# Second attention product with the operands' roles swapped, sums as a column, pairs transposed after normalising

### What is the reference?

```python
q_embed = jnp.stack([q_mag * jnp.cos(qp), q_mag * jnp.sin(qp)], axis=-1).reshape(B_, H, S_, 2 * D)
k_embed = jnp.stack([k_mag * jnp.cos(kp), k_mag * jnp.sin(kp)], axis=-1).reshape(B_, H, S_, 2 * D)
scores = jnp.einsum('bhsd,bhtd->bhst', q_embed, k_embed) / D ** 0.5
attn = jax.nn.softmax(scores, axis=-1)
out = jnp.einsum('bhst,bhtd->bhsd', attn, v)
out = out.transpose(0, 2, 1, 3).reshape(B_, S_, C)
return jnp.einsum('bsc,oc->bso', out, wo)
```

### Which lines change?

The second product swaps its operands. Each 128 x 128 piece of `pt` is now the stationary operand, and 65 columns move: the 64 columns of V of one head and one column of ones. A step has 8 such matmuls in place of 2 of 512 columns; queries are now on partitions, and each sum is a single column. VectorE copies 2 x 260 columns from PSUM, takes one reciprocal of 128 x 8, and multiplies with it broadcast into a bfloat16 tile `att` that holds both heads of the pair. When the second head is done, TensorE transposes the 8 pieces of `att` into a projection bank (`otr`), and VectorE copies them into `ai`. The transposes are put ahead of the next filling unit, in the last pair at step 6 of 16, and the very last behind two units of the coupling network.

```diff
@@ -20,6 +20,8 @@
 SQC = 1024
 QT = 512
 NCH = S // QT
+VD = D + 2
+VW = NP * VD
 
 
 C_B1, C_B2, C_B3, C_GB1, C_GB2, C_B4, C_GB3, C_AR, C_POPE, N_SM = 0, 8, 12, 14, 18, 20, 21, 22, 23, 31
@@ -76,7 +78,7 @@
         first = st[0] in ("qk", "v") and st[-1] == 0
         o.add(*st, bank=o.wbank() if first else None)
 
-    def pv(s, n, later, now):
+    def pv(s, n, turns):
         j, i = n // 64, n % 64
         key = (s, j, i // 32, i // 16 % 2, i % 16)
         if i % 16 == 0:
@@ -85,12 +87,22 @@
         o.add("pv", *key)
         if i % 16 == 15:
             o.add("evac", *key[:4])
-            for r in range(4):
-                later.append((now + 2 + 2 * r, ("rcp",) + key[:4] + (r,)))
-            later.append((now + 10, ("nmul",) + key[:4]))
+            if key[2]:
+                turns.append((s, j, key[3]))
 
     def attention(s):
-        later = []
+
+        turns = []
+
+        def turn():
+            o.add("otr", *turns.pop(0), bank=o.wbank())
+
+        def turn_then_put(st):
+
+            if turns and st[0] in ("qk", "v") and st[-1] == 0:
+                turn()
+            put(st)
+
         for j in range(NP):
             fills = []
             if j + 1 < NP:
@@ -143,10 +155,10 @@
                     if fills[pos][0] in ("qk", "v"):
                         given += 1
                         ahead += 1
-                    put(fills[pos])
+                    turn_then_put(fills[pos])
                     pos += 1
                 if n >= 2:
-                    pv(s, n - 2, later, n)
+                    pv(s, n - 2, turns)
                 for st in side.get(i, ()):
                     if st[0] == "ldu":
                         o.add(*st, bank=f"u{st[1] % 2}")
@@ -154,10 +166,8 @@
                         o.add(*st, bank=o.wbank())
                     else:
                         o.add(*st)
-                due = [st for t, st in later if t <= n]
-                later[:] = [(t, st) for t, st in later if t > n]
-                for st in due:
-                    o.add(*st)
+                if j == NP - 1 and i % 16 == 6 and turns:
+                    turn()
                 target = min(total, -(-total * (i + 1) // 60))
                 while given < target or (pos < len(fills) and fills[pos][0] not in ("qk", "v")):
                     if fills[pos][0] in ("qk", "v"):
@@ -166,16 +176,14 @@
                     if fills[pos][0] == "rope" and i % 16 in (14, 15, 0):
                         held.append(fills[pos])
                     else:
-                        put(fills[pos])
+                        turn_then_put(fills[pos])
                     pos += 1
                 while held and i % 16 not in (14, 15, 0):
                     put(held.pop(0))
             for st in held + fills[pos:]:
                 put(st)
         for n in (NP * 64 - 2, NP * 64 - 1):
-            pv(s, n, later, NP * 64)
-        for _, st in later:
-            o.add(*st)
+            pv(s, n, turns)
 
     def lnorm(s, tb):
         o.add("lnorm", s, tb)
@@ -315,6 +323,8 @@
 
         for ob in range(CK):
             unit("u", 0, ob)
+            if ob == 1:
+                o.add("otr", s, NP - 1, 1, bank=o.wbank())
             if ob == 4:
                 o.add("gca", s)
 
@@ -462,7 +472,8 @@
     w1t = R("w1t", "w", 0, CK * DM, BF16)
     pt = [R(f"pt{i}", "pt", i * 2 * K, SQC, BF16) for i in range(3)]
     xnb = [R(f"xnb{i}", "pt", i * 2 * K, DM, BF16) for i in range(2)]
-    stg, rec = R("stg", "pvs", 0, SQC, F32), R("rec", "pvs", 4 * K, SQC, F32)
+    att = [R(f"att{i}", "pvs", i * 2 * K, SQC, BF16) for i in range(2)]
+    stg, rec = R("stg", "pvs", 4 * K, TB // 2 * (D + 1), F32), R("rec", "pvs", 7 * K, TB // 2, F32)
     ut = [R(f"ut{i}", "u", i * 4 * K, DM, F32) for i in range(2)]
 
     ps_s = [nc.alloc_psum_tensor(f"ps_s{i}", [128, 1024], F32) for i in range(2)]
@@ -556,18 +567,29 @@
                     b, k = v_bank[(s, j // 4, blk)]
                     pe.wait_ge(sem[f"{b}_free"], k)
                 _, use = at("pvstart", s, j, hh, sq)
-                at_v = blk * 768 + j % 4 * 192 + hh * 64
+                at_v = blk * VW + (j % 4 * 2 + hh) * VD
                 for m in range(2):
                     if blk == 0:
                         free(f"pv{m}", use if m == 0 else use + pv1_off[s])
-                    mm = pe.matmul(ps_pv[m][:], V[j // 4][:, at_v:at_v + 128], pt[(n - 1) % 3][:, m * 512:(m + 1) * 512],
-                                   start=(blk == 0), stop=(blk == TB - 1))
+
+                    for t in range(4):
+                        mm = pe.matmul(ps_pv[m][:, t * (D + 1):(t + 1) * (D + 1)], pt[(n - 1) % 3][:, (4 * m + t) * 128:(4 * m + t + 1) * 128],
+                                       V[j // 4][:, at_v:at_v + D + 1], start=(blk == 0 and t == 0), stop=(blk == TB - 1), skip_group_check=True)
                     if blk == TB - 1 and m == 0:
                         mm.then_inc(sem["pv0_full"], 1)
                 if blk == TB - 1:
                     mm.then_inc(sem["pv1_full"], 1)
                 else:
                     mm.then_inc(sem["pv_done"], 1)
+            elif kind == "otr":
+                s, j, sq = key
+                bank, n = at(kind, *key)
+                pe.wait_ge(sem["norm_done"], nth("evac", s, j, 1, sq))
+                free(bank, n)
+                dst = pw(bank).bitcast(BF16)
+                for t in range(SQC // 128):
+                    mm = pe.transpose(dst[:, t * 128:(t + 1) * 128], att[sq][:, t * 128:(t + 1) * 128], ident[:])
+                mm.then_inc(sem[f"{bank}_full"], 1)
             elif kind == "gc1":
                 (s,) = key
                 bank, n = at(kind, *key)
@@ -662,7 +684,9 @@
                 if h == 0:
                     if tb == 0:
                         pe.wait_ge(sem["wo_ld"], 16 * (s + 1))
-                        pe.wait_ge(sem["nmul_done"], 2 * 4 * NP * (s + 1))
+                        for sq in range(2):
+                            b, k = at("otr", s, NP - 1, sq)
+                            pe.wait_ge(sem[f"{b}_free"], k)
                     free(bank, n)
                 for c in range(CK):
                     mm = pe.matmul(ps_s[tb % 2][:, h * 512:(h + 1) * 512], ai[c][:, tb * 128:(tb + 1) * 128],
@@ -914,26 +938,29 @@
                 s, j, hh, sq = key
                 n = nth(kind, *key)
                 _, use = at("pvstart", *key)
+                use = (use, use + pv1_off[s])
                 if n > 1:
-                    v.wait_ge(sem["nmul_done"], 2 * (n - 1))
-                v.wait_ge(sem["pv0_full"], use)
-                v.tensor_copy(stg[:, 0:512], ps_pv[0][:]).then_inc(sem["pv0_free"], 1)
-                v.wait_ge(sem["pv1_full"], use + pv1_off[s])
-                v.tensor_copy(stg[:, 512:1024], ps_pv[1][:]).then_inc(sem["pv1_free"], 1)
-            elif kind == "rcp":
-                s, j, hh, sq, r = key
-                _, use = at("pvstart", s, j, hh, sq)
-                v.wait_ge(sem["pv0_free"], use) if r < 2 else v.wait_ge(sem["pv1_free"], use + pv1_off[s])
-                lo, hi = hh * 64, 64 - hh * 64
-                v.reciprocal(rec[lo:lo + 64, r * 256:(r + 1) * 256], stg[hi:hi + 64, r * 256:(r + 1) * 256]).then_inc(sem["rcp_done"], 1)
-            elif kind == "nmul":
-                s, j, hh, sq = key
-                n = nth(kind, *key)
-                lo = hh * 64
+                    v.wait_ge(sem["norm_done"], n - 1)
+                w = 4 * (D + 1)
                 for m in range(2):
-                    v.wait_ge(sem["rcp_done"], 4 * n - 2 + 2 * m)
-                    v.tensor_mul(ai[j][lo:lo + 64, sq * SQC + m * 512:sq * SQC + (m + 1) * 512], stg[lo:lo + 64, m * 512:(m + 1) * 512],
-                                 rec[lo:lo + 64, m * 512:(m + 1) * 512]).then_inc(sem["nmul_done"], 1)
+                    v.wait_ge(sem[f"pv{m}_full"], use[m])
+                    v.tensor_copy(stg[:, m * w:(m + 1) * w], ps_pv[m][:, 0:w]).then_inc(sem[f"pv{m}_free"], 1)
+                for m in range(2):
+                    v.wait_ge(sem[f"pv{m}_free"], use[m])
+                s3 = stg[:].rearrange("p (t d) -> p t d", d=D + 1)
+                v.reciprocal(rec[:], stg[:, D::D + 1]).then_inc(sem["rcp_done"], 1)
+                if hh == 0 and (s, j) != (0, 0):
+
+                    b, k = at("otr", *((s, j - 1) if j else (s - 1, NP - 1)), sq)
+                    v.wait_ge(sem[f"{b}_full"], k)
+                v.wait_ge(sem["rcp_done"], n)
+                v.tensor_mul(att[sq][:].rearrange("p (t c) -> p t c", c=2 * D)[:, :, hh * D:(hh + 1) * D], s3[:, :, 0:D],
+                             rec[:].unsqueeze(2).broadcast_to([128, TB // 2, D])).then_inc(sem["norm_done"], 1)
+            elif kind == "otr":
+                s, j, sq = key
+                bank, n = at(kind, *key)
+                v.wait_ge(sem[f"{bank}_full"], n)
+                v.tensor_copy(ai[j][:, sq * SQC:(sq + 1) * SQC], pw(bank).bitcast(BF16)[:]).then_inc(sem[f"{bank}_free"], 1)
```

(16 more changed lines are left out.)

### What did one profiled run look like?

The page is one execution under the profiler, slowest core; times in us unless marked ns, Lnnn a source line. Parts: engine busy times, 40 slices in busy tenths (PEclk is TensorE's granted clock), DMA queues, the critical chain, the costliest instruction groups (busy, mean ns, idle before and its releaser), DMA issues.

```text
span 2020.2 us, 29379 instructions; the slowest of 8 cores (2011.5 to 2020.2 us)
## 1 busy us (share of the span) xinstructions
PE 1876.7 (93%) x8756; PEld 817.5 (40%) x8756; DVE 1264.6 (63%) x1605; ACT 1518.0 (75%) x1936; POOL 30.2 (1%) x38
## 2 busy tenths in 40 slices
PE   6999999999999998999799989999999999899995
PEld 3443344443443444444344434444343343344442
DVE  7577878787775534545464688777777744434544
ACT  5698888999999645655548978999999976554643
POOL 0100000000000000000000000000000000000000
PEclk9999999999999899999899999999999989999997
DMA  8300001111007101222521000000000150001122
GB/s 240 56 11 1 11 22 43 32 32 43 12 1 141 38 22 42 73 95 73 139 91 32 11 1 11 11 1 11 11 1 1 40 108 22 1 32 63 53 74 94
DMA packets 21748, 90.67 MB, mean 45 GB/s; under 512 B 2656, under 2 KB 2912, under 8 KB 20064
## 3 DMA queue, kind: packets, MB, share of 16 engines
q1 hardware_dynamic: 17280, 65.07, 9.7%
q0 software_dynamic: 4320, 23.73, 7.1%
HBM read 95.73 MB, written 16.78 MB: 56 GB/s over the span
## 4 chain that ended last, share of the span: by engine, by line
PE 74%; DVE 9%; ACT 7%; issue 6%; DMA 2%; DVEq 0%; ACTq 0%; SPq 0%
PE ps_s L546 21%; PE ps_pv L563 20%; PE ps_w L528 9%; PE ps_w L628 8%; PE ps_w L613 6%; PE ps_w L514 4%; ACT pt L747 3%; PE ps_s L668 3%; PE ps_w L640 2%; DMA lx<-x 1%; DVE yt L1064 1%; PE ps_w L580 1%; DMA ut<-x 1%; DMA out<-yt 1%; DVE ub L1053 1%
## 5 line engine op out<-in xcount | busy, mean ns | idle before, releaser
L747 ACT ACTIVATE pt<-ps_s 128x1024 bf16<-128x1024 f32 x1024 | 1017.3, 1026 | 119.1 <-PE ps_s L546 105.4
L563 PE MATMUL ps_pv<-pt,V 128*128 128x512 bf16 x2048 | 617.7, 382 | 18.5 <-DVE stg L920 13.8
L546 PE MATMUL ps_s<-qe,ke 128*128 128x512 bf16 x2048 | 614.8, 382 | 16.8 <-ACT pt L747 13.2
L928 DVE RECIPROCAL rec<-stg 64x256 f32<-64x256 f32 x256 | 425.3, 1710 | 2.8
L528 PE MATMUL ps_w<-xn,wqk 128*128 128x512 bf16 x1024 | 319.8, 381 | 6.2 <-DVE V L898 4.3
L563 PEld LDWEIGHTS ps_pv<-pt,V 128*128 128x128 bf16 x2048 | 200.4, 98 | 276.0 <-issue 43.9
L546 PEld LDWEIGHTS ps_s<-qe,ke 128*128 128x128 bf16 x2048 | 181.3, 98 | 306.9 <-issue 156.2
L786 ACT ACTIVATE h<-ps_w,sm 128x512 bf16<-128x512 f32 x144 | 98.7, 687 | 173.4 <-PE ps_w L628 96.0
L613 PE MATMUL ps_w<-xn,w1t 128*128 128x512 bf16 x768 | 181.6, 379 | 12.5 <-ACT ub L771 8.1
L528 PEld LDWEIGHTS ps_w<-xn,wqk 128*128 128x128 bf16 x1024 | 100.0, 98 | 129.3 <-issue 11.6
L514 PE MATMUL ps_w<-wvt,xn 128*128 128x512 bf16 x512 | 142.2, 385 | 2.6 <-DMA wvt<-wv 1.4
(11 more groups left out here) (130 smaller groups left out, 1410.0 us busy)
## 6 DMA issues: line engine op xcount, KB each, us to landing
ut<-x SPq DMA_DIRECT2D x32, 512.0 KB, 3.9
xt<-x SPq DMA_DIRECT2D x32, 512.0 KB, 4.0
out<-yt SPq DMA_DIRECT2D x32, 512.0 KB, 3.6
lx<-x SPq DMA_DIRECT2D x16, 512.0 KB, 8.4
wqk<-wqk POOLq DMA_DIRECT2D x16, 512.0 KB, 6.1
wvt<-wv POOLq DMA_DIRECT2D x4, 1024.0 KB, 10.8
w1t<-cnw POOLq DMA_DIRECT2D x2, 2048.0 KB, 18.5
gw<-gcw SPq DMA_DIRECT2D x2, 2048.0 KB, 21.0
```

Of the source, the lines that this page charges most:

```text
L546: mm = pe.matmul(ps_s[blk % 2][:, m * 512:(m + 1) * 512], ke[j % 2][hh][:, blk * 128:(blk + 1) * 128], qe[j % 2][hh][:, q0:q0 + 512], star ...
L563: mm = pe.matmul(ps_pv[m][:], V[j // 4][:, at_v:at_v + 128], pt[(n - 1) % 3][:, m * 512:(m + 1) * 512], start=(blk == 0), stop=(blk == TB ...
L747: act.activation(pt[(n - 1) % 3][:], ps_s[blk % 2][:], AF.Exp, bias=-8.0, scale=0.125).then_inc(sem["exp_done"], 1)
L928: v.reciprocal(rec[lo:lo + 64, r * 256:(r + 1) * 256], stg[hi:hi + 64, r * 256:(r + 1) * 256]).then_inc(sem["rcp_done"], 1)
```

### How fast was the old version?

| | us |
|---|---|
| time before, median of 3 | 2028.2 |
| lowest of them | 2023.05 |
| profiled execution: its own time | 2021.76 |
| its span in the trace, slowest core | 2020.2 |
| TensorE matmuls busy (PE) | 1876.7 (93%) |
| ScalarE busy (ACT) | 1518.0 (75%) |
| VectorE busy (DVE) | 1264.6 (63%) |

### Did it help?

Change in run time: -2.8%.

The changed kernel took 1965.78 us (median of 4 runs, 1964.81 to 1979.05) against 2026.6 us for the kernel before; the ratio is 0.9721, with a 95% interval of 0.9667 to 0.9774. (The ratio is taken between the fast executions alone, 2025.4 against 1968.9 us on average; one execution before, of 2130.67 us, was in the slow state and stands only in the median 2026.6.) The profiled execution took 1964.81 us, its span on the slowest core 1963.2 us.

A forecast was written before the change was run, and what follows sets the result against it. TensorE and ScalarE limit the attentions almost evenly, with ScalarE's exponentials the bound that stays. 2028 - 75 (second product) - 10 (VectorE's relief) + 30 (new turns) = 1973 us, between 1930 and 2045.

The forecast's parts named there:

- The price of a pair: Second product in the attentions: a weight load with 65 columns costs 27 to 40 ns, 0.22 to 0.32 us a step.
- The gain from it: Attentions: shorter second product saves TensorE 110 to 215 us, mostly becoming slack behind ScalarE; 75 us counted as won.
- VectorE's relief: Attentions: VectorE loses 425.3 us of off-path reciprocals that make copies from PSUM late; 10 us counted as won.
- The new turns: Attentions: 32 turns of eight transposes, 14 us of TensorE, some stalling 1 to 3 us for VectorE; 30 us lost.
- The strongest way to end slower: Attentions: less busy TensorE's clock falls to half, about 2180 us; slower by over 2% in any way has chance 0.14.
- the ceiling: ScalarE's idle time ahead of the attentions' exponentials, 119.1 us, limits the gain; whatever TensorE saves, the exponentials stay.

### Why was the prediction right?

The kernel took 1965.78 us, ratio 0.9721; the forecast was 1973 us, between 1930 and 2045. The main cause of the gain is the shorter second product on TensorE, which let ScalarE run its exponentials with fewer gaps. The change cut this product from 0.43 to 0.24 us a step (128 keys by 1024 queries of one head; 1024 steps in all); with the moving operand widened from 65 to 128 columns, and VectorE's work the same (801.7 against 801.3 us busy), the product took 0.45 us and the kernel 2038.56 us, 0.7% slower than the one before the change.

- **The price of a pair.** The prediction had no row for a weight load with 65 columns and put it at 27 to 40 ns, between 25 ns for one column and 55 ns for 128. It measured 30 ns, 43 ns with 96 columns and 56 ns with 128. The load, 98 ns by its own row of the profile, adds nothing to this that shows, also in a stream that lasts for whole attentions. The Trainium skill, "TensorE: Matmul & The Clock Gate", section "Back-to-back issue gap", gives about 56 ns for an isolated matmul of 128 columns and about 81 ns in a sustained stream of loads and matmuls; with 128 columns the stream here ran at 56 ns a pair, so that the first figure holds in it too.
- **The gain from it.** The prediction counted 75 us, out of 119.1 us that ScalarE idled ahead of the exponentials. The step from 128 to 65 columns is worth 69.4 us in the attentions. That TensorE's saving, 0.21 us a step or 215 us in all between these two, would mostly turn into slack was right: with 96 columns in between, the first half of it brought 45 us, the second only 26 us. The product of 128 columns is, however, about 0.02 us a step dearer than the one before the change, some 17 us of TensorE, which at the rate of that first half are worth some 7 us. By this estimate the term measured some 62 us: right in kind, a little smaller than forecast.
- **VectorE's relief.** The prediction counted 10 us for it. Its reason was that the reciprocals make the copies from PSUM late, for which the second product waited (13.8 us for the first of the two). With 426.6 us of reciprocals given back to VectorE the attentions grew by 7.0 us, but not for this reason: the wait for the copies was 7.7 us with and without them. Of the 7.0 us, 5.6 were lost at two of the new turns, where TensorE waited longer for VectorE to normalise. So no run shows the 10 us by the way that was forecast; that the wait is shorter than before may come from the shorter copies (422 ns for 260 columns; 688 ns for 512 before), which was not tested by itself. (The kernel with the reciprocals given back took 1986.01 us; most of the rest of its loss lies behind the attentions, where the added reciprocals stood ahead of a copy that TensorE waits for.) The 425 us were off the path, as forecast, though by busy time they were the largest thing that the change removed.
- **The new turns.** The prediction counted 30 us lost for the eight transposes at the end of each pair and half of the queries and for TensorE's waits for them. Holding them back until VectorE had normalised gave 16.6 us in the attentions, and a kernel of 1950.2 us: the waits do cost time. What the transposes themselves cost was not measured alone. An estimate for everything but the product: the change with 128 columns has attentions of 1246.9 us against 1233.3 us before, 13.6 us longer, of which some 7 us go to its dearer product; that leaves some 6 us for the turns less what VectorE's shorter work gave, where the prediction had 30 - 10 = 20 us. So the product brought some 62 us in place of 75, and the rest cost some 6 us in place of 20. The two errors nearly cancel, and that the sum came out within 8 us is in part luck.
- **The strongest way to end slower.** It was that a less busy TensorE would be granted half of its clock. It didn't happen: from 200 to 640 us the granted clock was 0.99, the upper of the two levels (2.4 GHz), with TensorE at 395.91 of 440 us. The clock stays near the lower level (1.2 GHz) for some 10 us at one place of each attention, in the kernel before too (0.55 from 670 to 680 us there): TensorE does small fp32 products of one column in the last pair of heads when it falls. Shorter falls stand elsewhere in both kernels (0.62 from 179 to 188 us before, 0.66 from 179 to 184 us after). These windows after the change show the long one of the first attention (PE, PEld, DVE, ACT, POOL, clock, DMA):

```profile
630.00:640.00 10.00, 9.12 (x109) 6.35 (x107) 1.66 (x4) 8.97 (x10) 0.00 (x0) 1.00 0.30 63
640.00:650.00 10.00, 10.00 (x53) 9.45 (x53) 0.16 (x1) 0.00 (x0) 0.00 (x0) 0.53 0.01 2
650.00:660.00 10.00, 9.32 (x100) 5.59 (x98) 0.97 (x3) 9.03 (x10) 0.00 (x0) 0.78 0.00 0
```

ScalarE does nothing from 640 to 650 us. The longest wait of an exponential for its scores in each attention lies at this place, and the change did not shorten it:

```profile
ACT pt L747 <- PE ps_s L546: 105.4, 207, 10.3
```

```profile
ACT pt L771 <- PE ps_s L557: 62.2, 56, 11.2
```

(Columns: us in total, times, longest us.) In the two attentions it was 9.4 and 10.3 us before and is 11.2 and 9.5 us after. So of the 119.1 us that the prediction called the ceiling, some 20 us, about 10 in each attention, were not to be had from the second product.

### What carries over to other kernels?

Where two engines take turns at the limit, price a saving by the idle time of the other one, and expect each further part of the saving to bring less: here 45 us for the first 107 us of TensorE's time and 26 us for the next 107 us. Swapping the operands pays where fewer columns move: here 8 x 65 = 520 a step in place of 1024, with one column for a sum in place of 64 columns of ones beside each head's values, as long as the pair's price still follows its columns. Work that is put into a busy engine's queue should come late enough that its input is ready: holding the transposes back by a few steps was worth 16.6 us. The relief of a busy engine is worth only the waits that end with it: giving VectorE 426.6 us of work back left the wait for its copies at 7.7 us.

### What did the runs show of the hardware?

A pair of a full weight load and a narrow matmul costs its columns down to 65: 56, 43 and 30 ns for 128, 96 and 65 columns, about 0.41 ns for each column less; with one column it was 25 ns in the kernel before, so the price flattens somewhere between. And back-to-back exponentials start faster than their own length. In the last pair of heads, where TensorE has no filling, its scores wait for ScalarE:

```profile
655.21 0.59 PE L557 MATMUL ps_s<-qe,ke 128*128 128x512 bf16 x2 [0.15 <-ACT pt L771]
...
657.12 0.59 PE L557 MATMUL ps_s<-qe,ke 128*128 128x512 bf16 x2 [0.15 <-ACT pt L771]
```

Two steps take 657.12 - 655.21 = 1.91 us, 0.96 us for each exponential, though one takes 1.024 us by itself. The limit that ScalarE sets is thus a little lower than its mean duration makes it look.
